# Class and patch tokens, two attentions, experts and splines: the experts' rows are added inside the second attention, the spline tables are made in the first

## The chip, the cores and the metric

The kernel runs on one core of a Trainium2 chip. A core has five instruction streams that run side by side and meet at semaphores: TensorE (PE: matmuls and transposes, with its weight loads shown as PEld), VectorE (DVE), ScalarE (ACT), GpSimd (POOL) and SyncE (SP), which here only issues DMA transfers. The metric is the device time of one execution in microseconds (us), the smaller the better.

## The reference

64 images of 224x224 go through a small vision tower. `h` has 66 tokens per image (2 class tokens and 64 patches) of width 128:

```
h = concat(cls_tok, concat(class_token, patches @ W + b) * pos_embed)     # 64 images x 66 tokens x 128
h = h + L0_attn(layernorm(h))      # 8 heads of 16, causal, biases
h = h + L0_ffn(layernorm(h))       # router: each token takes its best 2 of 8 experts, gated silu,
                                   # out = w1 * y(expert 1) + w2 * y(expert 2)
h = h + L1_attn(layernorm(h))      # one head of 128, no mask
h = h + L1_ffn(layernorm(h))       # each token takes 1 of 64 spline tiles: Wd, a table of
                                   # 16 bases and slopes per unit, Wu
```

## The kernel before, in words

The residual `resid` stays in SBUF for the whole kernel: 33 tiles of 128 tokens, tiles 0 to 31 the patches (two tiles for a group of 4 images, 16 groups), tile 32 the class tokens of all images. Four stages follow each other, each with a block of instructions for every engine that ends before the next begins.

1. `patch_attention`, the first attention (page time 10 to 345 us). In a loop over groups, the PE's order is written by hand: the score, transpose, value and output matmuls of group g, with the patch embedding's matmuls of a later group (line 460) set between them. One head set's softmax of an image goes round five engines: scores on PE, shift on DVE, exponential on ACT, sum and reciprocal on DVE (line 346), the division on POOL (`divide`, line 254, 4 per group), transposes on PE (line 503). POOL also does each group's inverse standard deviation (`norm_scale`, six small operations, lines 83 to 89) ahead of the divides, and the output bias (line 249) between divide 1 and 2. SP loads each group's images.
2. `experts`. A first part routes the tokens and writes normalised rows to DRAM; then 40 blocks of 256 rows of one expert each run through PE, ACT and DVE, while POOL fetches the rows of later blocks with indirect DMAs (line 971, two per block, 128 rows of 512 bytes each) and, after blocks 8, 13, 18, 23 and 28, splits the 1 MB of spline tables into three bf16 parts that add up to the float32 value (lines 983 to 988, five operations on 128x2048). DVE copies the weights of a block (line 998) before its matmuls. A last part fetches every token's two expert rows back with 66 indirect DMAs (line 1111) into a buffer for all tokens, and DVE adds them, weighted, to `resid` (line 1123) in three batches of 22.
3. `attention`, the second attention. DVE first works the mean and inverse deviation of all 33 tiles out, with a square root on ACT; then a pipeline over 16 groups: DVE normalises (line 1223), PE transposes and projects, DVE and ACT share the softmax (lines 1245 to 1250, 1302), DVE copies the values (line 1236) and adds the output to `resid` (line 1265). POOL copies the class columns of each group (line 1211, for which PE's projection waits) and then spreads four spline tables: 12 products of a table part with a mask (line 1433, 128x256 each) that write `tables`.
4. `splines`, the last stage, starts when all groups are done and reads `tables`.

Of the kernel before, what the change touches and what calls it, by code (L numbers as in the profile page):

```python
# [12 lines left out]
P = 128  # L13
IMAGES = 64
PATCHES = 64
CLS = 2
SEQ = CLS + PATCHES
D = 128
# [82 lines left out]
def patch_attention(nc, resid, ident, a, s_turns, token_stats):  # L101


    with ExitStack() as ctx:
# [49 lines left out]

        s_w = sem("pa_weights")
        s_w2 = sem("pa_weights_act")
        s_wp = sem("pa_patch_weights")
# [47 lines left out]
        def _(sp):  # L205
# [429 lines left out]
def experts(nc, resid, ident, a, parts, s_turns, stats, routed):  # L635
# [4 lines left out]
    with ExitStack() as ctx:  # L640
# [7 lines left out]
        w1, w2 = sb("ex_w1", [P, TILES]), sb("ex_w2", [P, TILES])  # L648
        block_expert = sb("ex_block_expert", [P, EBLOCKS], I32)
        from_row = sb("ex_from_row", [P, SLOTS], U32)  # L650
        dest_u = sb("ex_dest_row", [P, PICKS, TILES], U32)
        s_w = sem("ex_weights")
        s_kept = sem("ex_xn_rows_stored")
        s_ychain = sem("ex_combine_chain")
# [262 lines left out]
        with ExitStack() as main:  # L917
# [29 lines left out]
            compact = sb("ex_tables_compact", [P, SPLINES * 2 * QS])  # L947
            rest = sb("ex_tables_rest", [P, SPLINES * 2 * QS])
            s_tables = sem("ex_tables_loaded")
            s_tchain = sem("ex_tables_chain")  # L950
# [3 lines left out]
            def _(sp):  # L954
                sp.dma_start(compact[:], a["spline_tables"]).then_inc(s_tables, 16)
# [8 lines left out]
            def _(pool):  # L964
# [12 lines left out]
                ch = Chain(pool, s_tchain)  # L977
                pool.wait_ge(s_tables, 16)
# [1367 lines left out]
```

## Time and profile before

| What | us |
|---|---|
| three runs | 1260.64, 1259.47, 1260.27; median 1260.27 |
| the profiled execution | 1261.23 |
| its span, from the first instruction to the last | 1259.5 |
| first attention, per group (one `norm_scale` to the next) | 20.51 |
| second attention's main part, per group | 7.2 |
| busy over the span: PE, DVE, POOL, ACT | 838.3, 722.5, 563.4, 466.3 |

The profile shows the profiled execution alone; times on the page start at its first instruction. Busy shares over the whole span say little, since each stage has another limit: what a stage waits for is read in its own stretch.

### The profile page before, as it was taken

To read this page: it belongs to the slowest core of one execution; us is meant where nothing else is said; L and a number is where in the kernel's file an instruction comes from. 1 tells how busy PE (TensorE), PEld (TensorE's weight loads), DVE (VectorE), ACT (ScalarE), POOL (GpSimd) and SP (SyncE) were. 2 spreads that over 40 slices of the span, in tenths; PEclk is the share of its full clock that TensorE was granted. 3 is DMA by queue.
4 is the path that set the end of the run, shared out by engine and by line. 5 is a ranking of instruction groups with operands and counts; after the bars stand their busy time and mean duration, and the time that the engine had idled before them with its cause. 6 is when DMAs were issued, how large, how long until landed. Compare 5 with 4: busy or idle time off the path is not lost. (4 is left out here: it accounts for less than half of the span.)

```text
span 1259.5 us, 26789 instructions
## 1 busy us (share of the span) xinstructions
PE 838.3 (67%) x8367; PEld 659.4 (52%) x8367; DVE 722.5 (57%) x1593; ACT 466.3 (37%) x1003; POOL 563.4 (45%) x763
## 2 busy tenths in 40 slices
PE   5999999999756388991005898263337776767651
PEld 5777777777545278891003565030235555555540
DVE  1566565657455857760236766657636666665652
ACT  0333333343332144440002333350136666666651
POOL 2233333333210678855766999340123343444321
PEclk9999999999755589996556988555555555555555
DMA  6333333332023033351113000020168888888865
GB/s 220 145 115 115 115 118 117 127 121 90 1 82 106 13 95 83 80 89 50 52 48 140 0 0 0 3 69 1 29 152 200 206 206 214 201 209 205 210 157 150
DMA packets 94029, 136.44 MB, mean 108 GB/s; under 512 B 12560, under 2 KB 80704, under 8 KB 85152
## 3 DMA queue, kind: packets, MB, share of 16 engines
q1 hardware_dynamic: 69840, 78.13, 20.1%
q10 hardware_dynamic: 15248, 39.52, 13.1%
q0 software_dynamic: 8896, 18.24, 6.1%
q8 instruction: 21, 0.34, 0.1%
q14 instruction: 24, 0.20, 0.0%
HBM read 117.56 MB, written 18.22 MB: 108 GB/s over the span
## 5 line engine op out<-in xcount | busy, mean ns | idle before, releaser
L460 PE MATMUL pa_tokens<-pa_w_patch,pa_x 128*128 128x128 f32 x1216 | 172.5, 287 | 12.9 <-DMA pa_x<-in_x_tail 12.9
L460 PEld LDWEIGHTS pa_tokens<-pa_w_patch,pa_x 128*128 128x128 f32 x1216 | 149.5, 194 | 26.7 <-issue 22.5
L2002 POOL DMA_INDIRECT y_rows<-bl_y,sp_to_row x66 | 66.3, 1004 | 173.0 <-ACTq L2125 162.9
L254 POOL TENSOR_TENSOR pa_probs<-pa_probs,pa_rsum 66x528 f32<-66x528 f32 x64 | 69.6, 1087 | 112.7 <-DVE pa_rsum L346 112.7
L2098 ACT COPY bl_table<-tables 128x768 bf16 x132 | 99.9, 828 | 48.1 <-PE bl_ps_looked_up L2219 31.3
L1433 POOL TENSOR_TENSOR tables<-tables_parts,unit_mask 128x256 f32 x192 | 113.8, 626 | 0.0
L971 POOL DMA_INDIRECT ex_xring<-xn_rows,ex_from_row x80 | 82.2, 1028 | 28.4 <-issue 22.2
L2209 PE MATMUL bl_ps_y<-bl_wu,bl_hsT 128*64 128x128 f32 x264 | 36.5, 429 | 78.3 <-ACT bl_hsT L2112 78.3
L2048 DVE TENSOR_REDUCE bl_looked<-bl_ps_looked_up 128x128 f32<-128x384 f32 x132 | 72.8, 555 | 26.0 <-PE bl_ps_looked_up L2219 24.6
L2219 PEld LDWEIGHTS bl_ps_looked_up<-bl_table,bl_hot 128*64 128x64 bf16 x2112 | 61.3, 155 | 37.1 <-issue 21.1
L2219 PE MATMUL bl_ps_looked_up<-bl_table,bl_hot 128*64 128x48 bf16 x2112 | 69.1, 229 | 15.2 <-DVE bl_hot L2042 15.2
L2042 DVE TENSOR_SCALAR bl_hot<-bl_cells,bl_grid 128x2048 bf16<-128x2048 bf16 x66 | 46.7, 750 | 56.4 <-DMA bl_cells<-cells 56.4
L1111 POOL DMA_INDIRECT ex_picked<-picked_y,ex_dest_row x66 | 63.1, 956 | 35.6 <-issue 19.8
L1986 POOL DMA_INDIRECT bl_x<-xn_rows,sp_from_row x66 | 64.3, 975 | 29.8 <-issue 19.1
L416 ACT ACTIVATE pa_probs<-pa_probs 66x528 f32<-66x528 f32 x64 | 41.2, 643 | 87.2 <-DVE pa_probs L339 87.2
L2192 PE MATMUL bl_ps_h<-bl_xT,bl_wd 128*128 128x64 f32 x264 | 65.0, 428 | 10.0 <-DMA bl_wd<-in_spline_wd 8.6
L2192 PEld LDWEIGHTS bl_ps_h<-bl_xT,bl_wd 128*128 128x128 f32 x264 | 58.8, 328 | 20.8 <-issue 18.1
L1392 PE MATMUL at_ps_x<-ident,at_xs 128*128 128x128 f32 x1 | 0.4, 447 | 100.2 <-DVE at_xs L1223 100.2
L2209 PEld LDWEIGHTS bl_ps_y<-bl_wu,bl_hsT 128*64 128x64 f32 x264 | 23.5, 215 | 82.3 <-ACT bl_hsT L2112 61.5
L420 ACT COPY pa_probsT<-pa_m 66x528 f32<-66x528 f32 x64 | 37.8, 591 | 67.8 <-PE pa_m L503 67.8
L338 DVE TENSOR_REDUCE pa_top<-pa_scores 66x8 f32<-66x528 f32 x64 | 44.8, 700 | 26.5 <-PE pa_scores L492 25.2
L2122 ACT ACTIVATE bl_y<-bl_ps_y,bl_wu 64x128 f32<-64x128 f32 x132 | 47.9, 363 | 30.3 <-PE bl_ps_y L2209 27.8
(359 smaller groups left out, 1979.2 us busy)
## 6 DMA issues: line engine op xcount, KB each, us to landing
pa_x<-in_x SPq DMA_DIRECT2D x32, 1152.0 KB, 5.0
bl_cells<-cells ACTq DMA_DIRECT2D x33, 1024.0 KB, 7.5
bl_wu<-in_spline_wu SPq DMA_DIRECT2D x132, 65.0 KB
bl_wd<-in_spline_wd SPq DMA_DIRECT2D x132, 64.0 KB
picked_y<-ex_yring SPq DMA_DIRECT2D x40, 128.0 KB
at_wd<-in_wd_sums SPq DMA_DIRECT2D x1, 4096.0 KB, 12.4
ex_w_all<-in_expert_w SPq DMA_DIRECT2D x1, 3600.0 KB, 13.1
xn_rows<-ex_xn SPq DMA_DIRECT2D x3, 704.0 KB, 6.8
```

Of the source, the lines that this page charges most:

```text
L254: pool.tensor_tensor(probs[i][0:SEQ], probs[i][0:SEQ], rsum[0:SEQ, i, :, None].to_broadcast([SEQ, HEADS, SEQ]), ALU.mult).then_inc(s_p, 1)
L460: mm = nc.tensor.matmul(ps_tok[:, t * D:(t + 1) * D], x_patch[t][:, c, :], w_patch[:, c, :], start=(c == 0), stop=(c == PC - 1))
L971: pool.indirect_dma_start(out=x[z][:, h, :], out_offset=None, in_=xn_rows, in_offset=bass.IndirectOffsetOnAxis(ap=from_row[:, c:c + 1], ax ...
L1111: pool.indirect_dma_start(out=picked[:, k, t, :], out_offset=None, in_=picked_y, in_offset=bass.IndirectOffsetOnAxis(ap=dest_u[:, k, t:t + ...
L1433: pool.tensor_tensor(tables[:, t, :, n, :, :], hi_lo[:, n, ds(t * 2 * QS, 2 * QS)].rearrange("p (q c) -> p q c", c=2)[:, :, :, None] .to_b ...
L1986: pool.indirect_dma_start(out=x[z][:, pair, :], out_offset=None, in_=xn_rows, in_offset=bass.IndirectOffsetOnAxis(ap=from_row[:, c:c + 1], ...
L2002: pool.indirect_dma_start(out=y_rows, out_offset=bass.IndirectOffsetOnAxis(ap=to_row[:, c:c + 1], axis=0), in_=y[z][:, pair, :], in_offset ...
L2048: ch.mark(dve.tensor_reduce(looked[:, pair, :, :, half * HALF:(half + 1) * HALF].rearrange("p c u q -> p q (c u)"), ps_l[:, pair, half, 0: ...
L2098: nc.scalar.copy(table[b][z][:].rearrange("p q n c -> p (q n c)"), tables[:, ts[b]].rearrange("p q n c u -> p (q n c u)")).then_inc(s_tab, 1)
L2192: mm = nc.tensor.matmul(ps_h[:, now], wd[b][z][:], xT[z][:, now], start=True, stop=True)
L2209: mm = nc.tensor.matmul(ps_y[rows(b), b // 2 * D:(b // 2 + 1) * D], hsT[z][:, b // 2, rows(b)], wu[b][z][:, 0:P], start=True, stop=True)
L2219: mm = nc.tensor.matmul(ps_l[rows(b), b // 2, half, q * LOOK:(q + 1) * LOOK], hot[:, half * HALF + q, b * BLOCK:(b + 1) * BLOCK], table[b] ...
```

## The change

The five split operations leave the experts' blocks and are cut into 16 shares: POOL splits the four tables of a group (128x128 elements, five operations) between `norm_scale` and the first divide of a group of the first attention, and spreads one of the four tables (three products) behind each divide. SP loads the 1 MB of tables after the images of group 1. The last part of `experts` goes; POOL in the second attention fetches each group's expert rows instead, into three buffers used in turn, does `norm_scale` per group, and no longer copies class columns or spreads tables. DVE adds the rows of group g+3 (unit g+4; unit 0 is the class tile) between the shift and the division of group g+1 and takes the group's statistics there; the whole-tensor statistics and the square root go. ACT takes over the copy of the values and of the class columns. The loops of DVE and ACT over groups are unrolled.

```diff
+        EACH = SPLINES // GROUPS
+        SHARE = EACH * 2 * QS
+        compact = sb("pa_tables_compact", [P, SPLINES * 2 * QS])
+        rest = sb("pa_tables_rest", [P, SHARE])
+        parts = sb("pa_tables_parts", [P, PARTS, SHARE], BF16)
...
             for t in range(GT):
                 load(0, t)
-            with sp.Fori(1, GROUPS) as g:
+            for t in range(GT):
+                sp.wait_ge(s_xfree[t], 1)
+                load(1, t)
+            sp.dma_start(compact[:], a["spline_tables"]).then_inc(s_tables, 16)
+            with sp.Fori(2, GROUPS) as g:
                 for t in range(GT):
                     sp.wait_ge(s_xfree[t], g)
                     load(g, t)
...
+            def split_tables(g):
+                now = compact[:, ds(g * SHARE, SHARE)]
+                ch.apart()
+                ch.mark(pool.tensor_copy(parts[:, 0, :], now))
+                for n in range(1, PARTS):
+                    ch.apart()
+                    ch.mark(pool.tensor_tensor(rest[:], now if n == 1 else rest[:], parts[:, n - 1, :], ALU.subtract))
+                    ch.apart()
+                    ch.mark(pool.tensor_copy(parts[:, n, :], rest[:]))
+                ch.apart()
+            def spread_table(g, k):
+                for n in range(PARTS):
+                    ch.mark(pool.tensor_tensor(
+                        tables[:, ds(g * EACH + k, 1), :, n, :, :].rearrange("p o q c u -> p (o q) c u"),
+                        parts[:, n, k * 2 * QS:(k + 1) * 2 * QS].rearrange("p (q c) -> p q c", c=2)[:, :, :, None]
+                        .to_broadcast([P, QS, 2, HG]),
+                        unit_mask[:, None, None, :].to_broadcast([P, QS, 2, HG]), ALU.mult))
+            TABLE_MARKS = 2 * PARTS - 1 + EACH * PARTS
...
             def attention(g, more):
                 if more:
                     norm_scale(g + 3)
+                split_tables(g)
                 divide(g, 0)
+                spread_table(g, 0)
                 divide(g, 1)
                 if more:
                     add_output_bias(g + 1)
+                spread_table(g, 1)
                 divide(g, 2)
+                spread_table(g, 2)
                 divide(g, 3)
+                spread_table(g, 3)
...
+            pool.wait_ge(s_tables, 16)
             with pool.Fori(0, LAST) as g:
-                ch.enter(g, RSQRT_MARKS)
+                ch.enter(g, RSQRT_MARKS + TABLE_MARKS)
...
-                sp.dma_start(compact[:], a["spline_tables"]).then_inc(s_tables, 16)
...
                 for b in range(RINGS, EBLOCKS):
                     gather(b)
-                    if b == 8:
-                        ch.step(pool.tensor_copy(parts[:, 0, :], compact[:]))
-                    if b in (13, 23):
-                        n = (13, 23).index(b)
-                        ch.step(pool.tensor_tensor(rest[:], rest[:] if n else compact[:], parts[:, n, :], ALU.subtract))
-                    if b in (18, 28):
-                        ch.step(pool.tensor_copy(parts[:, (18, 28).index(b) + 1, :], rest[:]))
...
-            def _(pool):
-                for n in range(3):
-                    for t in range(n * CUT, (n + 1) * CUT):
-                        for k in range(PICKS):
-                            pool.indirect_dma_start(out=picked[:, k, t, :], out_offset=None, in_=picked_y,
-                                                    in_offset=bass.IndirectOffsetOnAxis(ap=dest_u[:, k, t:t + 1], axis=0))\
-                                .then_inc(s_back[n], 16)
...
-                for n in range(3):
-                    now = range(n * CUT, (n + 1) * CUT)
-                    dve.wait_ge(s_back[n], 16 * PICKS * CUT)
-                    for k, weight in ((0, w1), (1, w2)):
-                        for t in now:
-                            ch.mark(dve.scalar_tensor_tensor(out=resid[:, t, :], in0=picked[:, k, t, :],
-                                                             scalar=weight[:, t:t + 1], in1=resid[:, t, :],
-                                                             op0=ALU.mult, op1=ALU.add))
-                        ch.sync()
-                    tile_statistics(ch, stats, resid, now)
...
+        RINGS = 3
+        got = [sb(f"at_got{z}", [P, PICKS, GT, D]) for z in range(RINGS)]
...
-            pool.wait_ge(s_xT, 1)
-            with pool.Fori(0, GROUPS) as g:
-                pool.wait_ge(s_v_ps, g + 1)
-                pool.tensor_copy(xT[:, :, 0:CLS], xT_cls[:, ds(g * GROUP, GROUP), :]).then_inc(s_xc, 1)
-                for k in range(EACH):
-                    spread_table(pool, parts, unit_mask, tables, g * EACH + k, s_spread)
...
+            def gather(u):
+                z = u % RINGS
+                if u >= RINGS:
+                    pool.wait_ge(s_stats, u - RINGS + 1)
+                for n, t in enumerate(unit_tiles(u)):
+                    for k in range(PICKS):
+                        pool.indirect_dma_start(out=got[z][:, k, n, :], out_offset=None, in_=picked_y,
+                                                in_offset=bass.IndirectOffsetOnAxis(ap=dest_u[:, k, t:t + 1], axis=0))\
+                            .then_inc(s_got[z], 16)
+            def norm_scale(u):
+                pool.wait_ge(s_stats, u + 1)
+                rsqrt_steps(pool, ch, mv[:, :, 1], minus_half[:], veps[:], newton[:], rstd[:]).then_inc(s_rstd, 1)
+            gather(0)
+            gather(1)
+            pool.memset(minus_half[:], -0.5).then_inc(s_const, 1)
+            pool.wait_ge(s_const, 1)
+            gather(2)
+            for u in range(GROUPS + 1):
+                norm_scale(u)
+                if u + 3 <= GROUPS:
+                    gather(u + 3)
...
-            ch.step(norm_statistics(dve, ch, stats, mean[:], var[:], (t0[:], t1[:])))
-            rstd_steps(dve, ch, var[:], veps[:], root[:], t0[:], rstd[:], s_veps, s_root, 1).then_inc(s_rstd, 1)
-            dve.wait_ge(s_rstd, 1)
...
+            def add_picked(u):
+                tiles = unit_tiles(u)
+                z = u % RINGS
+                dve.wait_ge(s_got[z], gathered(u))
+                for k, weight in ((0, w1), (1, w2)):
+                    for n, t in enumerate(tiles):
+                        ch.mark(dve.scalar_tensor_tensor(out=resid[:, t, :], in0=got[z][:, k, n, :],
+                                                         scalar=weight[:, t:t + 1], in1=resid[:, t, :],
+                                                         op0=ALU.mult, op1=ALU.add))
+                    ch.sync()
+                for n in range(GT):
+                    ch.mark(dve.bn_stats(unit_stats[:, n, :], resid[:, tiles[n % len(tiles)], :]))
+                ch.sync()
+                for n in range(GT - 1):
+                    ch.mark(dve.bn_aggr(mv[:, n, :], unit_stats[:, n, :]))
+                ch.sync()
+                dve.bn_aggr(mv[:, GT - 1, :], unit_stats[:, GT - 1, :]).then_inc(s_stats, 1)
...
+                dve.wait_ge(s_rstd, g + 2)
...
-            def group(g, more, second):
-                if second:
+            def group(g):
+                if g + 2 < GROUPS:
                     normalise_group(g + 2)
-                if more:
-                    softmax(g + 1)
-                now = ds(g * EACH, EACH)
+                if g + 1 < GROUPS:
+                    shift(g + 1)
+                if g + 3 < GROUPS:
+                    add_picked(g + 4)
+                if g + 1 < GROUPS:
+                    divide(g + 1)
...
+            add_picked(0)
+            dve.wait_ge(s_rstd, 1)
             normalise(0, PTILES).then_inc(s_xs, 1)
+            add_picked(1)
             normalise_group(0)
-            keep_values(0)
+            add_picked(2)
             normalise_group(1)
-            softmax(0)
+            add_picked(3)
+            shift(0)
+            divide(0)
             dve.wait_ge(s_wd, 16)
-            with dve.Fori(0, LAST - 1) as g:
-                ch.enter(g, 1 + GT + 3 + GT - 1)
-                group(g, True, True)
-                ch.leave(LAST - 1)
-            group(LAST - 1, True, False)
-            group(LAST, False, False)
+            for g in range(GROUPS):
+                group(g)
...
+                nc.scalar.copy(xT[:, :, 0:CLS], xT_cls[:, g * GROUP:(g + 1) * GROUP, :]).then_inc(s_xT, 1)
+            def keep_values(g):
+                act.wait_ge(s_v_ps, g + 2)
+                nc.scalar.copy(v[0:SEQ], ps_v[0:SEQ, :].rearrange("p (i d) -> p i d", i=GROUP)).then_inc(s_v, 1)
...
-            act.wait_ge(s_veps, 1)
-            nc.scalar.activation(root[:], veps[:], ACT.Sqrt).then_inc(s_root, 1)
-            act.wait_ge(s_rstd, 1)
-            nc.scalar.activation(warm[:, 0:1], rstd[:, 0:1], ACT.Exp)
...
-                pe.wait_ge(s_xT, g + 2)
-                pe.wait_ge(s_xc, g + 1)
+                pe.wait_ge(s_xT, 2 * g + 3)
```

POOL in the first attention, from the end of `norm_scale` to the third divide of a group in the loop, before:

```order
L89 TENSOR_TENSOR pa_rstd<-pa_rstd,pa_newton 128x2
L253 ISA
L254 TENSOR_TENSOR pa_probs0<-pa_probs0,pa_rsum 66x528
L253 REGISTER_ALU
L254 TENSOR_TENSOR pa_probs1<-pa_probs1,pa_rsum 66x528
L249 ISA
L249 TENSOR_TENSOR resid<-resid,pa_b_out 128x256
L253 REGISTER_ALU
L254 TENSOR_TENSOR pa_probs2<-pa_probs2,pa_rsum 66x528
```

And after, the same place of the last group, which stands outside the loop and has neither `norm_scale` nor the bias:

```order
L272 CAST pa_tables_parts<-pa_tables_compact 128x128
L275 TENSOR_TENSOR pa_tables_rest<-pa_tables_compact,pa_tables_parts 128x128
L277 CAST pa_tables_parts<-pa_tables_rest 128x128
L275 TENSOR_TENSOR pa_tables_rest<-pa_tables_rest,pa_tables_parts 128x128
L277 CAST pa_tables_parts<-pa_tables_rest 128x128
L265 TENSOR_TENSOR pa_probs0<-pa_probs0,pa_rsum 66x528
L282 TENSOR_TENSOR tables<-pa_tables_parts,unit_mask 128x16x16 x3
L265 TENSOR_TENSOR pa_probs1<-pa_probs1,pa_rsum 66x528
L282 TENSOR_TENSOR tables<-pa_tables_parts,unit_mask 128x16x16 x3
L265 TENSOR_TENSOR pa_probs2<-pa_probs2,pa_rsum 66x528
L282 TENSOR_TENSOR tables<-pa_tables_parts,unit_mask 128x16x16 x3
L265 TENSOR_TENSOR pa_probs3<-pa_probs3,pa_rsum 66x528
```

The divides stand in their old order, with five split operations ahead of the first and three products ahead of each of the others.

DVE in the second attention, one group outside the loop, from its maximum (`at_top`) to the statistics of the output, before:

```order
L1245 TENSOR_REDUCE at_top<-at_ps_scores 66x4
L1246 TENSOR_TENSOR at_probs<-at_ps_scores,at_top 66x264
L1248 TENSOR_REDUCE at_rsum<-at_probs 66x4
L1249 RECIPROCAL at_rsum<-at_rsum 66x4
L1250 TENSOR_TENSOR at_probs<-at_probs,at_rsum 66x264
L1260 TENSOR_REDUCE wd_sum<-at_wd 128x4
L1236 COPY at_v<-at_ps_v 66x512
L1265 TENSOR_TENSOR resid<-resid,at_ps_o 128x256
L98 BN_STATS token_stats<-resid 128x6 x2
```

And after, one of the 16 unrolled groups:

```order
L1263 TENSOR_SCALAR at_xs<-resid,at_mv,at_rstd 128x128 x2
L1279 TENSOR_REDUCE at_top<-at_ps_scores 66x4
L1280 TENSOR_TENSOR at_probs<-at_ps_scores,at_top 66x264
L1250 SCALAR_TENSOR_TENSOR resid<-at_got2,pick_w0,resid 128x128 x2
L1250 SCALAR_TENSOR_TENSOR resid<-at_got2,pick_w1,resid 128x128 x2
L1255 BN_STATS at_unit_stats<-resid 128x6 x2
L1258 BN_AGGR at_mv<-at_unit_stats 128x2
L1260 BN_AGGR at_mv<-at_unit_stats 128x2
L1284 TENSOR_REDUCE at_rsum<-at_probs 66x4
L1285 RECIPROCAL at_rsum<-at_rsum 66x4
L1286 TENSOR_TENSOR at_probs<-at_probs,at_rsum 66x264
L1298 TENSOR_REDUCE wd_sum<-at_wd 128x4
```

Eight operations of `add_picked` stand between the shift and the sum of the softmax, and the copy of the values is gone from this engine.

POOL from the last fetch of the experts on, after:

```order
L954 UNCONDITIONAL_BRANCH
L1212 UNCONDITIONAL_BRANCH
L1222 DMA at_got0<-picked_y,dest_row 128x128 x2
L1222 DMA at_got1<-picked_y,dest_row 128x128 x4
L1232 MEMSET at_minus_half 128x2
L1222 DMA at_got2<-picked_y,dest_row 128x128 x4
L83 TENSOR_SCALAR at_veps<-at_mv 128x2
L84 TENSOR_TENSOR at_rstd<-at_veps,at_minus_half 128x2
L85 TENSOR_TENSOR at_newton<-at_rstd 128x2
L86 TENSOR_TENSOR at_newton<-at_newton,at_veps 128x2
L88 TENSOR_SCALAR at_newton<-at_newton 128x2
L89 TENSOR_TENSOR at_rstd<-at_rstd,at_newton 128x2
```

The block's only POOL work is now ten fetches, and then six operations of `norm_scale` and four fetches per group; before, all 66 fetches stood in a block of their own ahead of it.

## Rows read from the trace of the kernel before

**Rows 1.** Windows: length, busy (and count) of five engines, clock, DMA share, GB/s

```profile
36.00:324.00 288.00, 270.36 (x3333) 223.90 (x3331) 177.63 (x376) 109.72 (x226) 94.67 (x153) 1.00 0.31 112
449.00:572.00 123.00, 115.68 (x710) 105.67 (x708) 87.10 (x158) 51.55 (x118) 88.27 (x78) 0.98 0.37 81
574.80:800.80 226.00, 108.09 (x673) 69.42 (x673) 109.13 (x307) 42.36 (x101) 179.58 (x274) 0.70 0.13 39
681.50:777.60 96.10, 86.71 (x566) 56.56 (x566) 68.19 (x162) 32.85 (x82) 96.10 (x173) 0.90 0.00 0
```

**Rows 2.** Timeline of POOL, one group of the first attention: start, duration, [idle <-releaser]

```profile
161.16 0.22 POOL L83 TENSOR_SCALAR pa_veps<-pa_mv 128x2 f32<-128x2 f32 x1 [6.76 <-DVE pa_mv L321]
165.92 1.07 POOL L254 TENSOR_TENSOR pa_probs<-pa_probs,pa_rsum 66x528 f32<-66x528 f32 x1 [2.55 <-DVE pa_rsum L346]
168.29 1.17 POOL L254 TENSOR_TENSOR pa_probs<-pa_probs,pa_rsum 66x528 f32<-66x528 f32 x1 [1.30 <-DVE pa_rsum L346]
171.82 1.07 POOL L254 TENSOR_TENSOR pa_probs<-pa_probs,pa_rsum 66x528 f32<-66x528 f32 x1 [1.33 <-DVE pa_rsum L346]
173.84 1.06 POOL L254 TENSOR_TENSOR pa_probs<-pa_probs,pa_rsum 66x528 f32<-66x528 f32 x1 [0.95 <-DVE pa_rsum L346]
181.67 0.22 POOL L83 TENSOR_SCALAR pa_veps<-pa_mv 128x2 f32<-128x2 f32 x1 [6.77 <-DVE pa_mv L321]
```

**Rows 3.** Timeline of PE, the transposes behind a divide of that group

```profile
154.45 0.65 PE L503 MATMUL pa_m<-ident,pa_probs 66*66 66x66 f32 x8 [0.23 <-POOL pa_probs L254]
```

**Rows 4.** Groups of POOL's instructions over the span: sum, mean ns | idle before

```profile
L1433 POOL TENSOR_TENSOR tables<-tables_parts,unit_mask 128x256 f32 x192 | 113.8, 626 | 0.0
L983 POOL CAST tables_parts<-ex_tables_compact 128x2048 bf16<-128x2048 f32 x1 | 1.9, 1907 | 0.0
L986 POOL TENSOR_TENSOR ex_tables_rest<-ex_tables_compact,tables_parts 128x2048 f32<-128x2048 f32 x1 | 4.1, 4069 | 0.0
L249 POOL TENSOR_TENSOR resid<-resid,pa_b_out 128x256 f32 (+1 forms) x16 | 11.6, 726 | 5.4 <-DVE pa_xn L284 5.4
```

**Rows 5.** Timeline of the experts' blocks: PE's longest wait, and a POOL fetch

```profile
514.83 0.67 PE L1074 MATMUL ex_ps_h<-ex_xT,ex_wring 128*128 128x256 f32 x2 [2.80 <-DVE ex_act L1006]
...
548.75 1.28 POOL L971 DMA_INDIRECT ex_xring<-xn_rows,ex_from_row  x1 [0.30 <-issue]
```

**Rows 6.** The experts' last part: group of the 66 fetches, timeline of a batch's additions

```profile
L1111 POOL DMA_INDIRECT ex_picked<-picked_y,ex_dest_row x66 | 63.1, 956 | 35.6 <-issue 19.8 <-PEq L1101 15.7
...
603.62 6.00 DVE L1123 SCALAR_TENSOR_TENSOR resid<-ex_picked,ex_w,resid 128x128 f32<-128x128 f32 x22 [31.68 <-DMA ex_picked<-picked_y,ex_dest_row]
```

**Rows 7.** Timeline of DVE: second attention, one group; last two of the first

```profile
685.31 0.42 DVE L1245 TENSOR_REDUCE at_top<-at_ps_scores 66x4 f32<-66x264 f32 x1
686.68 0.42 DVE L1248 TENSOR_REDUCE at_rsum<-at_probs 66x4 f32<-66x264 f32 x1 [0.49 <-ACT at_probs L1302]
688.62 0.69 DVE L1236 COPY at_v<-at_ps_v 66x512 f32<-66x512 f32 x1
690.76 0.70 DVE L1223 TENSOR_SCALAR at_xs<-resid,at_mean,at_rstd 128x128 f32 x1 [0.35 <-issue]
692.00 0.42 DVE L1245 TENSOR_REDUCE at_top<-at_ps_scores 66x4 f32<-66x264 f32 x1
...
160.08 0.48 DVE L317 BATCH_NORM_STATS2 pa_stats<-resid 128x6 f32 x2 [0.19 <-DVE resid L314]
160.81 0.15 DVE L321 BATCH_NORM_AGGREGATE pa_mv<-pa_stats 128x2 f32<-128x6 f32 x1
```

**Rows 8.** Timeline of DVE: last normalisation of the second attention, first operation of the splines

```profile
777.59 0.41 DVE L1223 TENSOR_SCALAR at_xs<-resid,at_mean,at_rstd 128x128 f32 x1 [0.32 <-issue]
800.87 0.22 DVE L625 TENSOR_TENSOR sp_mean<-token_stats 128x33 f32<-128x33 f32 x1 [0.32 <-PEq L1134]
```

**Rows 9.** PE of the second attention: a wait, and a window of 7 us

```profile
709.74 0.71 PE L1346 MATMUL at_ps_q<-at_xT,at_w_qkv 128*128 128x264 f32 x2 [1.12 <-POOL at_xT L1211]
...
738.00:745.00 7.00, 6.82 (x33) 5.07 (x32) 3.25 (x9) 2.16 (x6) 7.00 (x14) 0.54 0.00 0
```

More of the change, by code:

```diff
@@ L1148, in attention @@
         EACH = SPLINES // GROUPS
-        mean, var, veps, root, rstd, t0, t1 = (
-            sb(f"at_{n}", [P, TILES]) for n in ("mean", "var", "veps", "root", "rstd", "t0", "t1"))
+        _, picked_y = routed
+        dest_u, w1, w2 = picks
+        RINGS = 3
+        got = [sb(f"at_got{z}", [P, PICKS, GT, D]) for z in range(RINGS)]
+        unit_stats = sb("at_unit_stats", [P, GT, 6])
+        mv = sb("at_mv", [P, GT, 2])
+        minus_half = sb("at_minus_half", [P, GT])
+        veps, newton, rstd = (sb(f"at_{n}", [P, GT]) for n in ("veps", "newton", "rstd"))
         xs = sb("at_xs", [P, GT, D])
-        warm = sb("at_warm", [P, 1])
         xT_cls = sb("at_xT_cls", [P, IMAGES, CLS])
@@ L1166, in attention @@
         s_dve = sem("at_dve_chain")
-        s_veps = sem("at_variances_ready")
-        s_root = sem("at_roots_ready")
+        s_pool = sem("at_pool_chain")
+        s_got = [sem(f"at_got_loaded{z}") for z in range(RINGS)]
+        s_stats = sem("at_unit_stats_ready")
+        s_const = sem("at_constants")
         s_rstd = sem("at_rstd_ready")
@@ L1246, in softmax, with divide @@
                 dve.tensor_tensor(probs[0:SEQ], images(ps_s, SEQ), wide(top), ALU.subtract).then_inc(s_sub, 1)
+            def divide(g):
                 dve.wait_ge(s_e, g + 1)
@@ L1302, in exps, with group @@
                 nc.scalar.activation(probs[0:SEQ], probs[0:SEQ], ACT.Exp, scale=1.0 / D ** 0.5).then_inc(s_e, 1)
-            def group(g, more, second):
-                if more:
+            def group(g):
+                if g + 1 < GROUPS:
                     project(g + 1)
@@ L1308, in group @@
                 nc.scalar.copy(probsT[0:SEQ], images(ps_pt, SEQ)).then_inc(s_pT, 1)
-                if second:
+                if g + 2 < GROUPS:
                     transposed(g + 2)
-                if more:
+                if g + 1 < GROUPS:
                     exps(g + 1)
                 act.wait_ge(s_o, g + 1)
-                nc.scalar.copy(o_cls[0:CLS, ds(g * GROUP, GROUP), :],
+                if g + 1 < GROUPS:
+                    keep_values(g + 1)
+                nc.scalar.copy(o_cls[0:CLS, g * GROUP:(g + 1) * GROUP, :],
                                ps_c[0:CLS, :].rearrange("p (i d) -> p i d", i=GROUP)).then_inc(s_c, 1)
-            act.wait_ge(s_veps, 1)
-            nc.scalar.activation(root[:], veps[:], ACT.Sqrt).then_inc(s_root, 1)
-            act.wait_ge(s_rstd, 1)
-            nc.scalar.activation(warm[:, 0:1], rstd[:, 0:1], ACT.Exp)
             act.wait_ge(s_xT_ps, 1)
             nc.scalar.copy(xT_cls[:].rearrange("p i c -> p (i c)"), ps_x[:, 0:P]).then_inc(s_xT, 1)
+            act.wait_ge(s_xT, 1)
             transposed(0)
             project(0)
+            keep_values(0)
             transposed(1)
             exps(0)
-            with act.Fori(0, LAST - 1) as g:
-                group(g, True, True)
-            group(LAST - 1, True, False)
-            group(LAST, False, False)
+            for g in range(GROUPS):
+                group(g)
         @block.tensor
@@ L2284, in build @@
         with nc.cleanup_on_exit():
-            patch_attention(nc, resid, ident, a, s_turns, stats)
+            patch_attention(nc, resid, ident, a, tables, unit_mask, s_turns, stats)
         with ExitStack() as mid:
-            parts = mid.enter_context(nc.sbuf_tensor("tables_parts", [P, PARTS, SPLINES * 2 * QS], BF16))
-            experts(nc, resid, ident, a, parts, s_turns, stats, routed)
-            attention(nc, resid, ident, a, parts, tables, unit_mask, s_turns, stats, wd_sum)
+            picks = (mid.enter_context(nc.sbuf_tensor("dest_row", [P, PICKS, TILES], U32)),
+                     *(mid.enter_context(nc.sbuf_tensor(f"pick_w{k}", [P, TILES], F32)) for k in range(PICKS)))
+            experts(nc, resid, ident, a, s_turns, stats, routed, picks)
+            attention(nc, resid, ident, a, s_turns, stats, wd_sum, routed, picks)
         splines(nc, resid, ident, a, scratch, out, tables, s_turns, stats, wd_sum)
```

62 lines of the change are left out of this document (16 added, 46 removed).

## The prediction

> **What bounds the kernel now.** I read the windows first, one per stage, because the busy shares over the whole span mix stages with different limits [rows 1]. In the first attention PE is busy 270.36 of 288.00 us (94%) at a granted clock of 1.00: that stage is PE's, and POOL with 94.67 us is a servant in it. In the experts' blocks PE has 115.68 of 123.00 us, so there is at most 7.3 us to win in that stretch. From the last block of experts (574.8) to the first operation of the splines (800.8) it is another picture: 226 us in which PE works for 108 and POOL for 180. The timelines say what lies in it. First 66 fetches, 0.956 us each with 0.30 us of issue between them, 1.25 us a fetch, while the DVE additions wait 31.68 us for a batch [rows 5, 6]. Then the second attention's pipeline, in which POOL is busy 96.10 of 96.10 us [rows 1]: 12 products of 0.626 us per group [rows 4], and PE's projection waits for POOL's class columns [rows 9]. DVE's own round there is 692.00 - 685.31 = 6.69 us [rows 7], so it follows POOL closely. The page's chain of waits shows only the last stores and is no help here.
>
> In the first attention the timeline of POOL gives the order of a group [rows 2]: `norm_scale` from 161.16 to 163.37 (165.92 less the idle 2.55), divides at 165.92, 168.29, 171.82 and 173.84, the next `norm_scale` at 181.67, 20.51 us later. POOL idles 2.55, 1.30, 1.33 and 0.95 us before the divides and 6.77 us before `norm_scale`. PE's transposes wait for the divide for 0.23 us [rows 3]: there is hardly any slack between the two, and PE takes its instructions in order.
>
> **First attention: what is added.** Split, per group: three casts and two subtractions of 128x128. A cast of 128x2048 takes 1.9 us, a subtraction 4.07 [rows 4]; with the fixed part that 0.626 us for a 256-wide product leaves, I estimate 0.30 and 0.43 us, together 1.76, and with 0.2 us for each of five steps that wait for the one before 2.7 us. That just fills POOL's idle 2.55 us: divide 0 comes at 163.37 + 2.70 = 166.07, 0.15 late. From there POOL works without a pause: divide 0 until 167.14, three products (1.88) until 169.02, divide 1 until 170.09, bias 0.73 [rows 4], products until 172.70, divide 2 until 173.77, products until 175.65, divide 3 until 176.72. It ended at 174.90, so it is 1.8 us late. The last three products and the next `norm_scale` fit into the idle 6.77 us. PE has no slack before divide 3, so each looped group grows by 1.8: 14 x 1.8 = 25 us; the two groups at the end, 1.5 each, 3 us. Bounds: nothing, if the embedding's matmuls behind the transposes fill the gap (nothing is removed, so no gain); and 0.6 more a group, if DVE's two normalisations each take 0.70 us beside a busy POOL, where one takes 0.41 beside an idle one [rows 7, 8]. They have slack behind `norm_scale`; I take nothing for it.
>
> PE's idle share then rises from 6% to (20.51 x 0.06 + 1.8) / 22.3 = 14%. In the second attention the granted clock is 0.90 in the mean, with windows at 0.54, which is nearly all at the lower level, 1.2 GHz, where PE waits for POOL in every group [rows 1, 9]; in the first attention it is 1.00. Had PE of the second attention run at 1.00 throughout, it would have been idle for some 19%. Straight between (6%, 1.00) and (19%, 0.90) 14% gives 0.94, or 1.1 us a group, 15 us; if 14% does not suffice, nothing. I take the middle, 8 us. The upper bound is 0.90: 19.3 us of PE's work per group x 0.11 = 2.1 us, 30 us.
>
> The Trainium skill (TensorE: Matmul & The Clock Gate, "A second HAM failure mode: psum-queue depth-cycling") says that short idle spells of the PE between groups of matmuls are enough for its clock to swing between two levels. It speaks against this change, which adds such spells to the longest stage; by it the 15 us above would be the better value, and the total 7 us higher. The trace agrees for the second attention and shows nothing of it at 94% busy.
>
> The load of the tables, 1 MB, stands on SP's queue between the images of groups 1 and 2. The queue moves 112 GB/s at a DMA share of 0.31 [rows 1], so some 3 us of the transfers' free time in a group of 20 us; the images of group 2 are wanted a group later. Nothing, at most 1 us. First attention: 25 + 3 + 8 = **+36 us** (0 to +66).
>
> **Experts: what goes.** Five operations on POOL, 3 x 1.9 + 2 x 4.07 = 13.9 us. POOL's fetches of rows run ahead by four buffers, so not all of it reaches PE; but DVE's copies slow beside these operations, and PE's longest wait in the stretch, 2.80 us, is one for DVE [rows 5]. All of PE's idle time there is 7.3 us [rows 1], and I take it that these operations cause most of it: **-7 us** (-9, if the matmuls beside them get shorter too, to -3, that one wait alone).
>
> **From the experts' end to the splines.** 226.0 us before. After: the first ten fetches 10 x 1.25 = 12.5, and 0.3 to land: 12.8. Then 14 rounds in which POOL does `norm_scale` and four fetches: 2.21 [rows 2] + 0.24 for the wait + 4 x 1.25 + 0.34, since one fetch of four should run beside a normalisation of DVE and take 1.28 instead of 0.94, as beside the experts' weight copies [rows 5, 6] = 7.8 us. DVE's round: 6.69, less the copy of the values (0.69) and the wait for the exponential (0.49), which the additions now fill [rows 7], plus four additions of 6.00/22 = 0.27 [rows 6], two statistics (0.48), two aggregations (0.15) [rows 7] and three waits of 0.19, 2.3: 7.8 us as well. The two engines work on different groups, three buffers apart, so a round is the longer, not the sum: 14 x 7.8 = 109. The last fetched group is normalised two DVE rounds and one `norm_scale` later, 2 x 7.8 + 2.45 = 18. From there to the splines it was 800.87 - 777.59 = 23.3 [rows 8], three rounds without new fetches; without POOL's products and the values' copy I take 21. Sum 12.8 + 109 + 18 + 21 = 161: **-65 us**. Bounds: rounds of 7.2, what DVE and POOL did before, -8 more; every fetch at 1.28 + 0.30, 1 us per round, 14 us less. ACT gets the copy of the values (0.69) and of the columns; with 32.85 of 96.10 us busy it has room, so nothing.
>
> The Trainium skill (SBUF - State Buffer, SBUF: two separate sides, "Who interferes with whom") has DVE and GpSimd share a pair of ports that one of them holds for a whole instruction, so that fetches prepared by GpSimd stand still meanwhile. The fetch rows show 0.34 us of it; a DVE copy lasts longer than that, so by the rule a fetch could lose 0.6 us, 4 us over the stage.
>
> **The sum.** -65 - 7 + 36 = -36 on the profiled execution of 1261.23 us gives 1225; that execution lies 0.96 us above the median of the three runs, so 1224.
>
> **The rivals.**
> *Cheaper than thought, 1194.* PE absorbs half of the divides' delay with the embedding's matmuls and keeps its clock (+14 instead of +36), and the second attention runs at 7.2 us a group (-8). For it: work without dependence stands between the transposes. Against: PE waits for each divide already.
> *TensorE at the lower level in the second attention, 1243.* A group has 566 / 96.1 x 7.2 = 42 matmul records, and 33 of them took 7.00 us at 0.54 [rows 1, 9]: 9.0 us a group, 1.2 more than 7.8, in 16 groups 19 us. For it: PE will wait for POOL and DVE in every group as now. Against: the mean clock was 0.90 under such waits.
> *The other side, slower: TensorE falls to 1.2 GHz in the first attention, 1291.* The place is the wait for divides 1 to 3. The balance of 36 us is gone when each looped group loses 36 / 14 = 2.6 us more, that is, when 2.6 us of its 19.3 us of PE work run at half speed; at a quarter of the work it is 4.8 us, 67 us in all, and 1291. For it: the clock falls in the second attention under short waits. Against: even there the mean stays at 0.90, and this stage stays at 86% busy.
> *The adding does not overlap, 1276.* POOL's `norm_scale` waits for DVE's statistics, and its fetches are queued behind it; DVE waits for fetches. If the three buffers don't decouple the two, a round is 7.8 + 2.3 + the landing, 11.5 us, and 14 x 3.7 = 52 us come on top: no gain. For it: nothing that the trace shows. Against: when `norm_scale` waits for a unit, two more units are fetched.
>
> **Chances and range.** The forecast 0.60, its own range 1210 to 1240; cheaper 0.13, slow clock in the second attention 0.14, slow clock in the first 0.07, no overlap 0.06. What a measurement of this kernel can tell from no change is about 0.2%, 2.5 us. Slower: the last two less their near ends, 0.11; same 0.02; faster 0.87. The range 1197 to 1250 leaves out those two and the near half of the cheaper case.
>
> **What would show it.** First attention: `norm_scale` to `norm_scale` 22 to 23.5 us instead of 20.51; waits of PE for the divides 1 to 3 of 0.5 to 1 us each; a clock of 0.94 to 1.00. Experts: no wait of PE over 2 us. Second attention: no stretch of 93 us without PE work; POOL's `norm_scale` every 7.8 us; 161 us from the last block to the splines. I am wrong if the first attention grows by less than 14 or more than 66 us, or a round of the second takes over 9 us.

## The result, and the profile after

| | before | after |
|---|---|---|
| runs | 1260.64, 1259.47, 1260.27, 1260.43 | 1223.33, 1228.34, 1225.89, 1223.05 |
| median | 1260.35 | 1224.61 |
| ratio | | 0.971, 95% interval 0.968 to 0.973 |
| span of the profiled execution | 1259.5 | 1221.2 |

Cut at the same instructions of both traces (first mask of `experts`, first fetch of its blocks, first fetch of the experts' rows, first operation of `splines`), the 38 us of the spans (between the medians it is 36) lie here:

| Stage | before | after | difference | predicted |
|---|---|---|---|---|
| first attention, to the first mask | 0 to 369.19 | 0 to 405.61 | +36.4 | +36 |
| routing | 369.19 to 439.06 | 405.61 to 475.47 | 0.0 | 0 |
| experts' blocks | 439.06 to 574.85 | 475.47 to 601.54 | -9.7 | -7 |
| fetching, adding, second attention | 574.85 to 800.87 | 601.54 to 761.51 | -66.0 | -65 |
| splines | 800.87 to 1259.5 | 761.51 to 1221.2 | +1.1 | 0 |

The windows of after, as in [rows 1]: most of the first attention, the experts' blocks, the third stage, and its rounds alone. The columns are length, busy time (and count) of PE, PEld, DVE, ACT and POOL, granted clock, DMA share, GB/s.

```profile
36.00:324.00 288.00, 258.81 (x2998) 213.62 (x2997) 159.78 (x340) 97.29 (x200) 190.75 (x352) 0.95 0.30 106
485.50:599.00 113.50, 112.67 (x710) 104.03 (x709) 76.26 (x158) 51.59 (x118) 77.41 (x72) 0.99 0.41 89
601.50:761.50 160.00, 114.41 (x673) 71.35 (x673) 95.96 (x313) 48.05 (x130) 98.64 (x170) 0.76 0.18 55
621.40:722.20 100.80, 84.23 (x496) 54.23 (x497) 70.68 (x232) 36.20 (x99) 78.27 (x131) 0.80 0.13 34
```

In the first 288 us PE is busy 11.6 us less (258.81 against 270.36), its matmul records fall from 3333 to 2998, and the clock went from 1.00 to 0.95; in the experts' blocks PE now idles for 0.8 us. The timeline of POOL shows a group of the first attention to set beside [rows 2]:

```profile
175.78 0.22 POOL L83 TENSOR_SCALAR pa_veps<-pa_mv 128x2 f32<-128x2 f32 x1 [6.34 <-DVE pa_mv L360]
...
180.86 1.06 POOL L265 TENSOR_TENSOR pa_probs<-pa_probs,pa_rsum 66x528 f32<-66x528 f32 x1 [0.34 <-DVE pa_rsum L385]
181.89 1.77 POOL L282 TENSOR_TENSOR tables<-pa_tables_parts,unit_mask 128x256 bf16 x3
183.61 1.07 POOL L265 TENSOR_TENSOR pa_probs<-pa_probs,pa_rsum 66x528 f32<-66x528 f32 x1
...
187.39 1.06 POOL L265 TENSOR_TENSOR pa_probs<-pa_probs,pa_rsum 66x528 f32<-66x528 f32 x1
188.41 1.77 POOL L282 TENSOR_TENSOR tables<-pa_tables_parts,unit_mask 128x256 bf16 x3
190.14 1.06 POOL L265 TENSOR_TENSOR pa_probs<-pa_probs,pa_rsum 66x528 f32<-66x528 f32 x1
...
197.97 0.22 POOL L83 TENSOR_SCALAR pa_veps<-pa_mv 128x2 f32<-128x2 f32 x1 [5.04 <-DVE pa_mv L360]
```

Counted from the group's first operation, the divides came at 4.76, 7.13, 10.66 and 12.68 us; now they come at 5.08, 7.83, 11.61 and 14.36, and no idle time stands before the last three. PE shows what that costs. First before, in the group of [rows 2] ([rows 3] is of the group ahead of it): the first score matmul of PE's group, its transposes behind divides 2 and 3, and the first score matmul of the next group. Then the same four in the group of after:

```profile
160.33 0.41 PE L489 MATMUL pa_scores<-pa_causal,pa_diag 66*66 66x132 bf16 x4
...
172.99 0.62 PE L503 MATMUL pa_m<-ident,pa_probs 66*66 66x66 f32 x8 [0.25 <-issue]
...
174.96 0.65 PE L503 MATMUL pa_m<-ident,pa_probs 66*66 66x66 f32 x8 [0.23 <-POOL pa_probs L254]
...
180.84 0.41 PE L489 MATMUL pa_scores<-pa_causal,pa_diag 66*66 66x132 bf16 x4
```

```profile
175.26 0.41 PE L528 MATMUL pa_scores<-pa_causal,pa_diag 66*66 66x132 bf16 x4
...
188.55 0.62 PE L542 MATMUL pa_m<-ident,pa_probs 66*66 66x66 f32 x8 [0.78 <-issue]
...
191.26 0.65 PE L542 MATMUL pa_m<-ident,pa_probs 66*66 66x66 f32 x8 [0.96 <-POOL pa_probs L265]
...
197.14 0.41 PE L528 MATMUL pa_scores<-pa_causal,pa_diag 66*66 66x132 bf16 x4
```

PE's group grew from 20.51 to 21.88 us at a clock of 1.00. Counted from `norm_scale` to `norm_scale` this group took 197.97 - 175.78 = 22.19 us; others took up to 24.5, and from 59.01 to 336.68 it is 23.14 on the average. Of these twelve groups four ran at 1.00 (21.86 to 22.33 us; 21.86 to 21.89 counted on PE), six at 0.93 and two at 0.86. The windows of a slow and of this group:

```profile
59.00:83.40 24.40, 22.02 (x234) 18.60 (x235) 12.25 (x27) 7.89 (x16) 15.18 (x28) 0.86 0.28 100
175.80:198.00 22.20, 19.74 (x247) 16.15 (x242) 13.00 (x27) 7.79 (x16) 15.23 (x29) 1.00 0.30 104
```

The second attention, first POOL (one round, `norm_scale` to `norm_scale`), then DVE in another round, and POOL's slowest fetch of that round:

```profile
667.59 0.22 POOL L83 TENSOR_SCALAR at_veps<-at_mv 128x2 f32<-128x2 f32 x1
...
670.05 1.14 POOL L1222 DMA_INDIRECT at_got<-picked_y,dest_row  x1 [0.22 <-issue]
671.49 1.24 POOL L1222 DMA_INDIRECT at_got<-picked_y,dest_row  x1 [0.30 <-issue]
673.04 0.94 POOL L1222 DMA_INDIRECT at_got<-picked_y,dest_row  x1 [0.31 <-issue]
674.29 1.02 POOL L1222 DMA_INDIRECT at_got<-picked_y,dest_row  x1 [0.30 <-issue]
675.38 0.22 POOL L83 TENSOR_SCALAR at_veps<-at_mv 128x2 f32<-128x2 f32 x1
```

```profile
646.44 0.73 DVE L1263 TENSOR_SCALAR at_xs<-resid,at_mv,at_rstd 128x128 f32<-128x128 f32 x2 [1.35 <-POOL at_rstd L89]
648.40 0.43 DVE L1279 TENSOR_REDUCE at_top<-at_ps_scores 66x4 f32<-66x264 f32 x1 [1.23 <-PE at_ps_scores L1398]
...
649.22 1.25 DVE L1250 SCALAR_TENSOR_TENSOR resid<-at_got,pick_w,resid 128x128 f32<-128x128 f32 x4
650.50 0.49 DVE L1255 BATCH_NORM_STATS2 at_unit_stats<-resid 128x6 f32<-128x128 f32 x2
...
649.31 1.32 POOL L1222 DMA_INDIRECT at_got<-picked_y,dest_row  x1 [0.31 <-issue]
```

POOL's round is 7.79 us and has no wait for another engine in it; in these rounds DVE waits for POOL's `rstd`, and never for a fetch.

### The profile page after: what moved, and what is told of

The parts are those of the page before. It is cut to its first block and busy times, and to the rows that moved or that the text cites. A ratio compares the mean times of both kernels' runs of the same rounds, so it can differ in the third digit from the quotient of the medians.

```text
span 1221.2 us, 26717 instructions
## 1 busy us (share of the span) xinstructions
PE 863.2 (71%) x8367; PEld 675.5 (55%) x8367; DVE 696.8 (57%) x1599; ACT 472.4 (39%) x1032; POOL 608.1 (50%) x925
## 5 line engine op out<-in xcount | busy, mean ns | idle before, releaser
L499 PE MATMUL pa_tokens<-pa_w_patch,pa_x 128*128 128x128 f32 x1216 | 178.4, 293 | 12.4 <-DMA pa_x<-in_x_tail 12.4
L499 PEld LDWEIGHTS pa_tokens<-pa_w_patch,pa_x 128*128 128x128 f32 x1216 | 154.7, 200 | 26.0 <-issue 22.4
L282 POOL TENSOR_TENSOR tables<-pa_tables_parts,unit_mask 128x256 bf16 (+1 forms) x192 | 113.7, 618 | 0.0
L1003 POOL DMA_INDIRECT ex_xring<-xn_rows,ex_from_row x80 | 85.3, 1066 | 28.6 <-issue 23.8
L1222 POOL DMA_INDIRECT at_got<-picked_y,dest_row x66 | 69.2, 1049 | 35.3 <-issue 18.3
L542 PE MATMUL pa_m<-ident,pa_probs 66*66 66x66 f32 x512 | 45.2, 237 | 28.0 <-POOL pa_probs L265 15.8
L2142 ACT ACTIVATE bl_y<-bl_ps_y,bl_wu 64x128 f32<-64x128 f32 x132 | 47.9, 363 | 30.7 <-PE bl_ps_y L2229 28.2
```

What stands on the lines that cost most here:

```text
L282: ch.mark(pool.tensor_tensor(tables[:, ds(g * EACH + k, 1), :, n, :, :].rearrange("p o q c u -> p (o q) c u"), parts[:, n, k * 2 * QS:(k + ...
L499: mm = nc.tensor.matmul(ps_tok[:, t * D:(t + 1) * D], x_patch[t][:, c, :], w_patch[:, c, :], start=(c == 0), stop=(c == PC - 1))
L1003: pool.indirect_dma_start(out=x[z][:, h, :], out_offset=None, in_=xn_rows, in_offset=bass.IndirectOffsetOnAxis(ap=from_row[:, c:c + 1], ax ...
L1222: pool.indirect_dma_start(out=got[z][:, k, n, :], out_offset=None, in_=picked_y, in_offset=bass.IndirectOffsetOnAxis(ap=dest_u[:, k, t:t + ...
```

## The experiments

Eight kernels; before ran beside them at 1261.71 us (the first four) and 1263.95 us (the last four). Where a ratio with its interval is given the kernel was run four times, otherwise once. The unrolled loops and the copies that moved to ACT were not tried by themselves.

**Without the table work.** `split_tables` and `spread_table` are not called in the first attention; VectorE zeroes `tables` ahead of it.

```diff
-                split_tables(g)
                 divide(g, 0)
-                spread_table(g, 0)
...
+                dve.memset(tables[:], 0.0)
```

> The changed kernel without the split and without the products of the spline tables in the first attention (the tables are set to zero once by VectorE ahead of that stage, so this part of the computation is left out; the stage is read by itself). Theory: the growth of the first attention by 36 us comes from POOL's table work, so norm_scale to norm_scale falls from 23.2 back to 20.5 to 20.7 us and the clock in the stage from 0.94 back to 0.99 or 1.00. Rival (the load of the tables between the images, or the rest of the change, slows the stage): the period stays above 22 us.

Measured: 20.51 us a group (83.19 to 329.29, 12 groups) at a clock of 1.00; the whole 1211.41 us, of which the zeroing takes 26. The window to set beside that of before in [rows 1]:

```profile
60.00:348.00 288.00, 270.22 (x3335) 224.34 (x3333) 180.66 (x374) 108.97 (x225) 93.68 (x154) 1.00 0.32 112
```

The whole growth of the stage is POOL's table work; the load of the tables and the rest of the change cost it nothing.

**The table work in POOL's idle spells.** The same operations in another order.

```diff
                     norm_scale(g + 3)
-                split_tables(g)
+                spread_table(g, 2)
                 divide(g, 0)
-                spread_table(g, 0)
+                spread_part(g, 3, 0)
...
                 divide(g, 3)
-                spread_table(g, 3)
+                if more:
+                    split_tables(g + 1)
+                    spread_table(g + 1, 0)
+                    spread_table(g + 1, 1)
```

> The same table work, placed in POOL's idle spells: three products between norm_scale and divide 0, one each ahead of divides 1, 2 and 3, and the next group's split and six products behind divide 3. Theory (the products delay the divides, PE waits for them, and its clock falls for these waits): the divides come when they came before the change, a group takes 20.5 to 21.2 us, the clock is 0.98 or more, the first attention is within 9 us of before and the kernel at 1188 to 1200 us. Rival (POOL's work itself costs the stage, wherever it stands, through what it shares with VectorE): the period stays at 22.5 to 23.5 us and the time at 1216 to 1228.

Measured: 1187.75 us, 0.940 of before (0.937 to 0.943): 20.5 us a group, clock 1.00. The window of the stage, and POOL's timeline of a group, which shows idle time before each divide again:

```profile
36.00:324.00 288.00, 269.53 (x3328) 223.20 (x3327) 181.94 (x376) 109.44 (x227) 219.83 (x396) 1.00 0.32 110
...
165.27 1.07 POOL L265 TENSOR_TENSOR pa_probs<-pa_probs,pa_rsum 66x528 f32<-66x528 f32 x1 [0.47 <-DVE pa_rsum L394]
...
167.64 1.17 POOL L265 TENSOR_TENSOR pa_probs<-pa_probs,pa_rsum 66x528 f32<-66x528 f32 x1 [0.73 <-DVE pa_rsum L394]
...
171.17 1.06 POOL L265 TENSOR_TENSOR pa_probs<-pa_probs,pa_rsum 66x528 f32<-66x528 f32 x1 [0.76 <-DVE pa_rsum L394]
...
173.18 1.07 POOL L265 TENSOR_TENSOR pa_probs<-pa_probs,pa_rsum 66x528 f32<-66x528 f32 x1 [0.37 <-DVE pa_rsum L394]
...
176.90 3.68 POOL L281 TENSOR_TENSOR tables<-pa_tables_parts,unit_mask 128x256 bf16 x6 [0.28 <-POOL pa_tables_parts L277]
181.37 0.22 POOL L83 TENSOR_SCALAR pa_veps<-pa_mv 128x2 f32<-128x2 f32 x1 [0.79 <-DVE pa_mv L369]
```

So the work itself costs next to nothing: POOL is busy 219.83 of 288 us in that stage, against 94.67 before, and the first mask of `experts` comes at 370.39, 1.2 us later than before. Its place had cost the other 35 us.

**Spare matmuls in PE's waits.**

```diff
+                if i > 0 and more:
+                    for _ in range(2):
+                        nc.tensor.matmul(ps_m1[:, 3 * D:4 * D], w_patch[:, 0, :], w_patch[:, 1, :], start=True, stop=True)
                 pe.wait_ge(s_p, g * GROUP + i + 1)
```

> The changed kernel with two spare matmuls of 128x128 (0.24 us each at full clock, into unused columns of PSUM) ahead of PE's wait for each of divides 1, 2 and 3: 1.4 us of needless work per group where PE idles for 2.4. Theory (the clock falls because of the idle spells): it goes from 0.94 to 0.98 or more, PE's useful work per group falls by 1.2 us or more, a group takes 21.3 to 22.4 us and the kernel 1200 to 1212 us. Rival (the clock falls for another reason than PE's idle spells): the clock stays within 0.02 of 0.94, a group takes 23.2 to 24.7 us, the kernel 1224 to 1245.

Measured: 1211.48 us, 0.960 of before (0.957 to 0.963), 13 us less than after. The group of the spare matmuls, and the window to set beside those of before and after:

```profile
L541 PE MATMUL pa_m<-pa_w_patch 128*128 128x128 f32 x180 | 30.7, 296 | 0.5 <-ACT pa_xnT L437 0.5
```

```profile
36.00:324.00 288.00, 274.18 (x3279) 228.72 (x3278) 165.34 (x353) 102.27 (x212) 198.39 (x366) 1.00 0.32 110
```

PE does 30.7 us of work more that nobody needs, 2.0 us a group where 1.4 were expected, and a group takes 21.9 us instead of 23.1 (59.04 to 343.86, 13 groups): the clock is 1.00 again, while the divides are as late as in after (divide 3 at 14.28 us). This tells the two costs apart: late divides take a group from 20.5 to 21.9 us, the clock that falls for PE's waits takes it on to 23.1. The 13 groups regain 15.8 us; the end of the stage, from the last `norm_scale` to the first mask, takes 2.1 us longer than in after.

**The split in the experts' blocks too.** The five operations on 128x2048 stand behind blocks 8 to 28 as before, beside the new split.

> The changed kernel with the five split operations on 128x2048 put back behind the experts' blocks 8, 13, 18, 23 and 28, on top of the split in the first attention (their result is not used). Theory: the experts' part, from its first fetch to the first fetch of the second attention, goes from 126 us back to 134 to 136, with one wait of PE of 2.5 us or more. Rival (the 9.7 us came from the end of the experts' part, not from these operations): it stays at 125 to 128 us.

Measured: 136.1 us (476.02 to 612.10), and 1234.68 in all. The waits of PE in that stretch (sum, times, longest) have the row that after lacks:

```profile
PE ex_ps_h L1112 <- DVE ex_act L1044: 6.8, 4, 2.8
```

The windows of the stretch, this run and after:

```profile
476.00:611.00 135.00, 119.82 (x720) 108.70 (x720) 88.52 (x160) 54.02 (x121) 95.91 (x85) 0.94 0.39 87
...
475.47:601.50 126.03, 116.69 (x720) 107.12 (x720) 77.52 (x160) 54.04 (x121) 85.26 (x80) 0.95 0.38 85
```

The theory holds, at the upper end of its range. 6.8 of the 10 us are these four waits; the rest is time in which PE is busy, 119.82 us in 135 against 116.69 in 126. On DVE the copy of the weights is what slows: 0.93 us on the average of the 40 here (0.92 before), 0.64 in after.

**The table move alone.** The first attention of after, the rest of before without split and products (the class columns stay with POOL).

> One part alone: the table work in the first attention as in the change, but the experts' rows fetched and added in a block of their own, as before, and the second attention as before without the products. Theory (the first attention pays 36 us, the experts' blocks give back 10, and the second attention only falls from POOL's 7.2 us a group to DVE's own 6.2 to 6.7, 8 to 16 us over 16 groups): 1268 to 1282 us, slower than before. Rival (POOL's products were most of what held the second attention): 1250 us or less.

Measured: 1280.22 us, 1.012 of before (1.009 to 1.015): 1.2% slower, little, but clear of the noise. The third stage takes 217.2 us (604.09 to 821.26) instead of 226.0: without POOL's products the rounds of the second attention take 6.6 us on the average (707.13 to 799.19, 14 rounds, 5.5 to 8.0 each), and POOL is idle in them. Not DVE, as expected, but PE is then the busiest engine: 64.37 of 67 us from 732 to 799 at a clock of 0.87, DVE 45.87.

**The adding alone.** Tables split and spread as before, but with 12 products behind each group's fetches:

```diff
                 if u + 3 <= GROUPS:
                     gather(u + 3)
+                if u > 0:
+                    for k in range(EACH):
+                        spread_table(pool, parts, unit_mask, tables, (u - 1) * EACH + k, s_spread)
```

> The other part alone: the experts' rows fetched and added in the second attention as in the change, but the tables split in the experts' blocks as before and spread by POOL behind each group's fetches in the second attention. Theory (POOL's round there is the sum of its work, 7.8 + 7.2 = 15 us, 16 rounds): 270 to 285 us from the last block of the experts to the splines instead of 226, and 1300 to 1322 us. Rival (fetches overlap with products, so that a round stays under 12 us): 1265 us or less.

Measured: 1302.47 us, 3% slower; a round of POOL is 14.8 us:

```profile
716.03 0.22 POOL L83 TENSOR_SCALAR at_veps<-at_mv 128x2 f32<-128x2 f32 x1
...
730.81 0.22 POOL L83 TENSOR_SCALAR at_veps<-at_mv 128x2 f32<-128x2 f32 x1
```

The stage takes 259.9 us (578.54 to 838.45), 10 less than the least that was expected: the last two full rounds have no fetches and are 10 us long (789.92 to 800.18 to 810.10), and the last products end at 819.41, beside the end of the pipeline. Each part alone loses 1 to 3%, both together gain 3%: in the second attention POOL has room for either the products or the fetches.

**Half the fetches.** With the tables in the gaps:

```diff
-                    for k in range(PICKS):
+                    for k in range(1):
```

> The kernel with the tables in the gaps, but only the first of the two expert rows is fetched (VectorE adds it twice, so this part of the computation is left out). POOL's round in the second attention falls from 7.8 to 5.3 us. Theory (POOL sets the round of the second attention): the round falls to VectorE's own 6.4 to 6.8 us, 14 to 20 us over the stage and 6 more from the first fetches: 1162 to 1170 us. Rival (another chain, through TensorE and ScalarE, stands right behind POOL): the round stays above 7.4 us and the time above 1176.

Measured: 1168.59 us; the third stage 139.6 us (567.25 to 706.81) instead of 158.0 (565.84 to 723.88) with all fetches. The round is 6.13 us at a clock of 0.97 (607.84 to 613.97), 6.6 on the average, and POOL's `norm_scale` now waits for DVE:

```profile
656.61 0.22 POOL L83 TENSOR_SCALAR at_veps<-at_mv 128x2 f32<-128x2 f32 x1 [0.99 <-DVE at_mv L1269]
```

In the round of 6.13 us DVE is busy 5.71. Over 90 us of rounds (600 to 690) PE is busy 85.28 at a clock of 0.88 and DVE 74.96, so which of the two holds the longer rounds is not shown.

**Without the refining step.** With the tables in the gaps:

```diff
-                rsqrt_steps(pool, ch, mv[:, :, 1], minus_half[:], veps[:], newton[:], rstd[:]).then_inc(s_rstd, 1)
+                pool.sem_inc(s_turns, 1)
+                ch.step(pool.tensor_scalar(veps[:], mv[:, :, 1], EPS, None, ALU.add))
+                pool.tensor_tensor(rstd[:], veps[:], minus_half[:], ALU.pow).then_inc(s_rstd, 1)
```

> The kernel with the tables in the gaps, and the inverse deviation of the second attention taken from the power operation alone, without the four operations of the refining step behind it: POOL's round is shorter by 1.2 us, 6.6 instead of 7.8. Theory (POOL sets the round): a round takes 6.6 to 7.0 us and the kernel 1170 to 1178 us. Rival (the fetches' landing or VectorE's statistics set it, not POOL's time): 7.4 us or more, 1182 us or more.

Measured: 1171.91 us, 0.927 of before (0.925 to 0.929); a round 6.66 us (577.92 to 677.78, 15 rounds). Where POOL waits for nobody it is less, 6.16 us in the first three:

```profile
584.08 0.23 POOL L1238 TENSOR_SCALAR at_veps<-at_mv 128x2 f32<-128x2 f32 x1
...
590.24 0.24 POOL L1238 TENSOR_SCALAR at_veps<-at_mv 128x2 f32<-128x2 f32 x1
```

Four of the 15 rounds are 7.3 to 8.8 us long, with POOL waiting for DVE's statistics. This is the fastest version that does all the work, with the root as the power operation gives it; 1187.75 is what the order alone gives.

## Why the prediction came out right

1224 was forecast, 1224.61 measured. The mechanism of each stage was forecast in the main; that the total agrees to 1 us is luck, since in the first attention three terms are off by 6, 10 and 4 us and cancel. Step by step:

- *Split ahead of divide 0.* Right in the main: it fills the idle 2.55 us. In the group shown it ends at 180.51, and divide 0, 0.3 us late, waits the last 0.34 us for DVE's sum; in the group from 59.01 divide 0 waits 0.25 us for the split and comes at 5.00, 0.24 late (0.15 forecast). A cast takes 0.29, a subtraction 0.43 us, as estimated from the wide ones.
- *Divide 3 is 1.8 us late, and PE has no slack.* Right in kind, too large in size. Counted from `norm_scale` divide 3 is 1.68 us late; but `norm_scale` itself comes 0.52 us behind the start of PE's group, where it came 0.83 behind it before, so that for PE the divide is 1.37 late. PE's two waits there, 0.78 and 0.96 instead of 0.25 and 0.23, are 1.26 us longer, and its group of full clock is 21.88 - 20.51 = 1.37 us longer: 14 x 1.37 = 19 of the 25 us.
- *The clock.* The term was mis-sized. I took 8 us, the middle between nothing and 15. PE's groups average 23.15 (58.09 to 335.93, 12 groups), 1.27 more than the one at full clock: 14 x 1.27 = 18 us. The straight line between the two rows (14% idle, 0.94, 15 us; 17 if worked out as the upper bound was) was the better reading; the window of after gives 0.95. That these 18 us are the price of waits, and not of anything else in the change, the spare matmuls show: 21.9 us a group at 1.00. The trace has waits of 0.8 and 1.0 us in a stage that stays 90% busy, and groups at 1.00, 0.93 and 0.86 beside each other. The rule on short idle spells in the Trainium skill (TensorE: Matmul & The Clock Gate, "A second HAM failure mode: psum-queue depth-cycling") agrees with that.
- *The two groups at the end, 3 us.* Less than nothing: from the last `norm_scale` to the first mask it is 46.0 us (359.63 to 405.61) instead of 44.4, but the loop begins 1.1 us earlier, and its first group grew by 1.4 us only (24.5 against 23.1), where the two terms above count 2.6 for it. Together -0.7. So the delay, 6 us too large, the clock, 10 us too small, and these, 4 us too large, cancel.
- *The experts, -7.* -9.7, just beyond the bound of -9. The four waits are 6.8 us; that PE's own time falls by some 3 us as well I had put at 2.
- *Third stage, -65.* -66.0. The first ten fetches 12.5 us (12.8 forecast), 14 rounds of 7.73 (7.8), then 17.4 to the last normalisation at 739.60 (18), and 21.9 to the splines (21).
- *DVE's round of 7.8 us.* Wrong without consequence: half the fetches show 6.13. The additions take 1.25 us, a little more than estimated, but the normalisations take 0.73 us for two and the waits between the small operations are short. In after POOL alone sets the round, which the last two kernels show by shortening POOL's part in two ways.
- *One fetch of four slower.* Right in size: 1.24 us where the rest take 0.94 to 1.14, a loss of 0.30, and of 0.44 at most (1.38). The neighbour is another: the fetch of 1.32 us shown above begins beside DVE's additions at 649.22, not beside a normalisation. The lock of the Trainium skill (SBUF - State Buffer, SBUF: two separate sides, "Who interferes with whom") agrees in kind. The loss of 0.6 us that the prediction worked out by it shows in no round.

Of the rivals, the slow clock in the second attention came in part, 0.80 in the rounds where the rival took 0.54, and cost next to nothing: PE idles for 16.6 of their 100.8 us, 1.3 in every 7.8, behind POOL. The fall in the first attention came too, down to 0.95: 0.7 us a group more than the forecast held for it (1.27 against 8/14), where 2.6 would have decided. The additions overlap entirely.

## What to carry to other kernels

When work is moved to an engine with idle time, count where its idle spells lie and what waits at the end of each: here 8.4 us of work per group (POOL's 15.2 against 6.8) cost 1 us in all in spells that nobody waits behind, and 36 when they stood ahead of operations that the bound engine waits for. TensorE's waits cost twice here, 1.4 us a group as such and 1.3 through the clock, so each such microsecond was worth nearly two. Two parts that each lose alone can gain together, when one frees the engine that the other needs; judge them as a pair.

## What was not expected of the hardware

Needless matmuls made the kernel faster: 30.7 us of them in the waits brought the granted clock from 0.95 to 1.00 and a group from 23.1 to 21.9 us. The splines took 1.1 us longer after the change (459.7 against 458.6) though nothing in them was touched; no run explains that, and in the eight other kernels, which do not touch them either, they took 459.7 to 462.8.
